# Softmax sums by 64 columns of ones, first loads split and reordered, and a new order of steps

## The edit

`sums` multiplies by 64 columns of ones instead of 32, so that each sum appears at once on all 64 rows of its head: two products of 256 columns instead of four of 128. `collect`, `invert` and `spread` are gone; `divide` inverts 128x256 elements instead of 128x128 and multiplies straight out of `psV`. The load of the first layer's `wqkv` (768 KB) becomes three of 256 KB, and one tile of `rope` (128 KB of 384) is loaded by itself; the identity and the first weights go ahead of the own rows of `x`. The steps stand in a new order throughout, on every engine.

```diff
-    xstats.0 xroot.0 xnorm.0 fill.2 xstats.1 xroot.1 xnorm.1 fill.1 turnx.0 turnx.1 early.0 nroot.0 lanes.0
-    lanes.1 early.1 table.0 project.0 raw.0 square.0 project.1 project.2 raw.1 acopy.0 projectv.0 lengths.0
-    xstats.2 acopy.1 square.1 project.3 lengths.1 sine.0 sine.1 keep.0 root.0 cosine.0 root.1 table.1 cosine.1
+    xstats.0 xroot.0 xnorm.0 turnx.0 early.0 xstats.1 xroot.1 nroot.0 lanes.0 fill.2 project.0 project.1
+    fill.1 xnorm.1 square.0 lengths.0 turnx.1 projectv.0 raw.0 square.1 lengths.1 raw.1 lanes.1 early.1
+    project.2 table.0 sine.0 xstats.2 sine.1 keep.0 cosine.0 square.2 root.0 root.1 acopy.0 projectv.1 keep.1
...
-        ones = sb("ones", [P, QUARTER])
+        ones = sb("ones", [P, HALF])
-        rden = sb("rden", [P, P])
-        weighted = sb("weighted", [P, MICRO // 2])
+        rden = sb("rden", [P, MICRO // 2])
...
                 (x_in[:, 0:FRONT, :], x[0:FRONT * P, :].rearrange("(t p) d -> p t d", p=P), "x_front"),
+                (consts[:, 0:SHIFTS], consts_in[:, 0:SHIFTS], "ident"),
+                (wqkv_sb[:, 0, 0:INNER], wqkv[:, 0, 0:INNER], "wqk0_first"),
                 (x_in[:, FRONT:WINDOW_TILES, :], x[FRONT * P:xw, :].rearrange("(t p) d -> p t d", p=P), "x_own"),
-                (consts[:, 0:SHIFTS], consts_in[:, 0:SHIFTS], "ident"),
-                (wqkv_sb[:, 0, :], wqkv[:, 0, :], "wqkv0"),
                 (qk_scale[:, 0], scales_in[:, 0], "scales0"),
-                (rope[:, 0:TILES], rope_in[:, 0:TILES], "rope0"),
+                (rope[:, 0], rope_in[:, 0], "rope00"),
+                (wqkv_sb[:, 0, INNER:2 * INNER], wqkv[:, 0, INNER:2 * INNER], "wqk0_second"),
+                (wqkv_sb[:, 0, 2 * INNER:QKV], wqkv[:, 0, 2 * INNER:QKV], "wv0"),
+                (rope[:, 1:TILES], rope_in[:, 1:TILES], "rope0"),
                 (x_in[:, WINDOW_TILES:SLOTS, :], x[xw:, :].rearrange("(t p) d -> p t d", p=P), "x_others"),
                 (vec[:, :], vec_in, "vec"),
...
-                elif kind == "collect":
-                    act.wait_ge(a_products, (u + 1) * SLOTS)
-                    need(act, a_divided, u)
-                    act.activation(weighted[:, :], psV[:, 0:MICRO // 2], ACT.Copy).then_inc(a_weighted, 1)
...
-                elif kind == "invert":
-                    dve.wait_ge(a_sums, u + 1)
-                    need(dve, a_spread, u)
-                    DVE.reciprocal(rden[:, :], psV[:, MICRO // 2:MICRO // 2 + P]).then_inc(a_inverted, 1)
                 elif kind == "divide":
-                    dve.wait_ge(a_weighted, u + 1)
-                    dve.wait_ge(a_spread, u + 1)
+                    dve.wait_ge(a_sums, u + 1)
                     need(dve, a_linear, u // HEAD_GROUPS)
                     first = u % HEAD_GROUPS * GROUP // 2
-                    DVE.tensor_tensor(oaT[:, first:first + GROUP // 2, :], weighted[:, :], psV[:, MICRO // 2:MICRO],
+                    link(DVE.reciprocal(rden[:, :], psV[:, MICRO // 2:MICRO]))
+                    DVE.tensor_tensor(oaT[:, first:first + GROUP // 2, :], psV[:, 0:MICRO // 2], rden[:, :],
                                       ALU.mult).then_inc(a_divided, 1)
...
                 elif kind == "sums":
-                    pe.wait_ge(a_weighted, u + 1)
                     pe.wait_ge(a_joined, u + 1)
-                    for h in range(GROUP):
-                        final = PE.matmul(psV[h * QUARTER:(h + 1) * QUARTER, MICRO // 2:MICRO // 2 + P], ones[:, :],
-                                          dve_sum[:, h * P:(h + 1) * P], **one)
+                    for r in range(2):
+                        final = PE.matmul(psV[r * HALF:(r + 1) * HALF, MICRO // 2:MICRO], ones[:, :],
+                                          pair_halves(dve_sum[:, :], r), **one)
                     final.then_inc(a_sums, 1)
-                elif kind == "spread":
-                    pe.wait_ge(a_inverted, u + 1)
-                    for k in range(GROUP // 2):
-                        at = MICRO // 2 + k * P
-                        for r in range(2):
-                            row = (2 * k + r) * QUARTER
-                            final = PE.matmul(psV[r * HALF:(r + 1) * HALF, at:at + P],
-                                              ident[:, row:row + 1].to_broadcast([P, DH]), rden[:, :], **one)
-                    final.then_inc(a_spread, 1)
```

More of the change, by code:

```diff
@@ L13 @@
 SCHEDULE = [(step.split(".")[0], int(step.split(".")[1])) for step in """
-    xstats.0 xroot.0 xnorm.0 fill.2 xstats.1 xroot.1 xnorm.1 fill.1 turnx.0 turnx.1 early.0 nroot.0 lanes.0
-    lanes.1 early.1 table.0 project.0 raw.0 square.0 project.1 project.2 raw.1 acopy.0 projectv.0 lengths.0
-    xstats.2 acopy.1 square.1 project.3 lengths.1 sine.0 sine.1 keep.0 root.0 cosine.0 root.1 table.1 cosine.1
-    square.2 xroot.2 q.0 rotate.0 qsq.0 norm.0 raw.2 nroot.1 T.0 rotate.1 sine.2 raw.3 sine.3 norm.1 project.4
@@ L18 @@
[L18 to L52, removed]
@@ L53 @@
-    avalues.29 avalues.30 otanh.0 avalues.31 collect.3 mnorm.3 join.3 turnh.3 copyh.3 sums.3 invert.3 up.9
-    up.10 spread.3 gelu.9 gelu.10 gate.9 up.11 divide.3 oput.0 gelu.11 gate.10 alinear.1 gate.11 down.3
-    ystats.1 store.3 yroot.1 ynorm.1 ogain.1 otanh.1 oput.1
+    xstats.0 xroot.0 xnorm.0 turnx.0 early.0 xstats.1 xroot.1 nroot.0 lanes.0 fill.2 project.0 project.1
+    fill.1 xnorm.1 square.0 lengths.0 turnx.1 projectv.0 raw.0 square.1 lengths.1 raw.1 lanes.1 early.1
+    project.2 table.0 sine.0 xstats.2 sine.1 keep.0 cosine.0 square.2 root.0 root.1 acopy.0 projectv.1 keep.1
@@ new lines @@
+    cosine.1 raw.2 rotate.0 rotate.1 norm.0 norm.1 project.3 fill.3 xroot.2 table.1 T.0 raw.3 square.3 acopy.1
+    copyqk.0 lengths.2 T.1 copyqk.1 project.4 lengths.3 square.4 xnorm.2 scores.0 cosine.2 maximum.0 maximum.1
+    aturn.2 nroot.1 acopy.2 sine.2 exp.0 kv.0 cosine.3 rotate.2 weights.0 root.2 norm.2 root.3 exp.1 sine.3
+    weights.1 ksq.0 klen.0 kroot.0 q.0 lengths.4 table.2 qsq.0 rotate.3 raw.4 sine.4 root.4 probs.0
+    copyprobs.0 norm.3 probs.1 copyprobs.1 qlen.0 kunit.0 values.0 take.0 values.1 take.1 T.2 T.3 project.5
@@ new lines @@
+    qroot.0 copyqk.2 copyqk.3 scores.1 maximum.2 maximum.3 exp.2 exp.3 kvals.0 fill.4 output.0 residual.0
+    cosine.4 weights.2 weights.3 qunit.0 projectv.2 raw.5 square.5 kT.0 probs.2 copyprobs.2 probs.3 values.2
+    copyprobs.3 cosine.5 values.3 keep.2 qT.0 take.2 sine.5 fill.1 lengths.5 take.3 output.1 rotate.4
+    residual.1 shift.0 mstats.0 kTcopy.0 root.5 qTcopy.0 ascores.0 ascores.1 aexp.0 aexp.1 norm.4 q.1
+    ascores.2 qsq.1 ascores.3 aexp.2 T.4 mroot.0 mnorm.0 turnh.0 aexp.3 copyh.0 qlen.1 ascores.4 aexp.4
@@ new lines @@
+    ascores.5 rotate.5 qroot.1 up.0 add.1 ascores.6 copyqk.4 table.3 norm.5 aexp.5 T.5 ascores.7 qunit.1 up.1
+    aexp.6 copyqk.5 gelu.0 scores.2 gate.0 add.2 maximum.4 add.3 qT.1 gelu.1 gate.1 up.2 qTcopy.1 ascores.8
+    table.4 avalues.0 gelu.2 gate.2 aexp.7 aexp.8 avalues.1 maximum.5 down.0 avalues.2 avalues.3 add.4 exp.4
+    store.0 turnx.2 table.5 ascores.9 early.2 lanes.2 ascores.10 weights.4 project.6 probs.4 project.7 exp.5
+    weights.5 raw.6 probs.5 square.6 aexp.9 copyprobs.4 project.8 ascores.11 avalues.4 avalues.5 copyprobs.5
@@ new lines @@
+    add.5 lengths.6 add.7 square.7 values.4 cosine.6 square.8 join.0 sine.6 rotate.6 values.5 take.4 lengths.7
+    take.5 avalues.6 avalues.7 sums.0 root.6 aexp.10 aexp.11 output.2 norm.6 ascores.12 raw.7 add.9 residual.2
+    raw.8 aexp.12 T.6 copyqk.6 ascores.13 shift.1 add.10 aexp.13 divide.0 ascores.14 mstats.1 sine.7 cosine.7
+    add.11 aexp.14 projectv.3 ascores.15 cosine.8 mroot.1 mnorm.1 root.7 avalues.8 avalues.9 aexp.15 keep.3
+    avalues.10 rotate.7 ascores.16 aexp.16 ascores.17 turnh.1 rowscores.0 rowmax.0 copyh.1 rowexp.0 aexp.17
@@ new lines @@
+    ascores.18 add.12 up.3 up.4 projectv.4 rowweights.0 rowturn.0 gelu.3 avalues.11 rowcopy.0 lengths.8 gate.3
+    avalues.12 avalues.13 avalues.14 sine.8 add.13 add.15 aexp.18 rowvalues.0 up.5 norm.7 join.1 rotate.8
+    gelu.4 ascores.19 ascores.20 rowtake.0 gelu.5 gate.4 aexp.19 root.8 avalues.15 add.17 sums.1 rowoutput.0
+    gate.5 down.1 add.18 ascores.21 norm.8 aexp.20 add.19 aexp.21 store.1 T.7 turnx.3 early.3 rowresidual.0
+    lanes.3 add.20 add.21 ascores.22 T.8 copyqk.7 copyqk.8 aexp.22 project.9 square.9 divide.1 lengths.9 raw.9
@@ new lines @@
+    project.10 scores.3 keep.4 alinear.0 cosine.9 square.10 maximum.6 maximum.7 projectv.5 ascores.23 raw.10
+    exp.6 exp.7 ascores.24 ystats.0 avalues.16 avalues.17 lengths.10 weights.6 sine.9 sine.10 yroot.0
+    weights.7 cosine.10 avalues.18 aexp.23 keep.5 avalues.19 probs.6 probs.7 ascores.25 copyprobs.6
+    copyprobs.7 values.6 root.9 root.10 values.7 ynorm.0 aexp.24 avalues.20 rotate.9 ascores.26 norm.9 take.6
+    take.7 aexp.25 rotate.10 norm.10 aexp.26 add.23 T.9 copyqk.9 output.4 T.10 copyqk.10 ascores.27 aexp.27
@@ new lines @@
+    residual.4 ascores.28 shift.2 join.2 scores.4 aexp.28 mstats.2 maximum.8 add.25 mroot.2 avalues.21
```

(28 more changed lines are left out.)

## What the kernel has to compute

```python
xn = _layernorm(x)
# attention: q = layer_norm(xn) @ Wq ; k, v = layer_norm(xn) @ Wkv ; both l2-normed
sim  = einsum('bhid,bjd->bhij', q, k)
attn = softmax(sim, axis=-1)                  # its denominators are the sums of this change
out  = einsum('bhij,bjd->bhid', attn, v)
s    = layer_norm(out.reshape(b, n, h * dh) @ Wout)
# local block, twice: x = x + local_attention(rotary(l2norm(h @ wqkv))) @ wo ; x = x + geglu_mlp(x)
g    = silu(local_block(xn))
return x + s * g
```

## Where the time went without the edit

| what | value |
|---|---|
| time, median of 3 (lowest to highest) | 134.41 us (134.20 to 134.89) |
| the profiled execution: its own time | 134.48 us |
| its span, slowest core | 132.7 us (cores 130.8 to 132.7) |
| busy: TensorE / VectorE / ScalarE / GpSimd | 115.7 / 96.9 / 89.7 / 88.6 us |
| wait of TensorE, 0 to 60 us, longest | 2.3 us, for `sq` of ScalarE |
| `vec` load: size, issue to landing | 72.5 KB, 10.6 us |
| chain that ended last, shares | TensorE 48%, VectorE 18%, issue 13%, DMA 8% |
| `spread` (L1011) on the chain, two of four | 0.59 and 0.44 us |
| `sums` (L1001) on the chain, three of four | 0.35, 0.36 and 0.43 us |

### Profiler output for the unedited kernel

How to read it: one execution, slowest core, us unless ns; L and a number is a source line. 1 busy time by engine, 2 the same in 40 slices (tenths; PEclk the granted TensorE clock), 3 DMA queues, 4 the chain that set the end, 5 groups by cost and what they waited for, 6 DMA issues and landing times.

```text
span 132.7 us, 2996 instructions; the slowest of 8 cores (130.8 to 132.7 us)
## 1 busy us (share of the span) xinstructions
PE 115.7 (87%) x1004; PEld 70.8 (53%) x1004; DVE 96.9 (73%) x224; ACT 89.7 (68%) x242; POOL 88.6 (67%) x93
## 2 busy tenths in 40 slices
PE   6968397979898879999999959999999999899860
PEld 2332033464665636674566636767447856576550
DVE  1642599599999988856794798584999787646573
ACT  4033538487788959998978438579599669990720
POOL 4273998998848269993699699269999029922010
PEclk9999959999999999999999999999999999999999
DMA  7799999700000120000000000300121000000000
GB/s 82 201 279 277 256 285 312 204 27 0 0 2 5 31 48 0 5 0 0 0 5 0 0 2 12 74 0 0 35 49 40 0 5 0 0 7 0 0 20 22
DMA packets 4847, 7.58 MB, mean 57 GB/s; under 512 B 672, under 2 KB 2720, under 8 KB 4832
## 3 DMA queue, kind: packets, MB, share of 16 engines
q1 hardware_dynamic: 4832, 7.39, 21.3%
HBM read 5.82 MB, written 0.13 MB: 45 GB/s over the span
## 4 chain that ended last, share of the span: by engine, by line
PE 48%; DVE 18%; issue 13%; DMA 8%; ACT 4%; POOL 4%; SPq 2%; POOLq 0%; DVEq 0%; ACTq 0%
DMA vec<-in_vec 8%; PE psS L977 7%; PE psV L992 7%; PE psX L1057 5%; PE psY L1100 4%; PE psZ L1073 3%; DVE ss L817 3%; PE psX L1198 2%; PE psY L1120 2%; SPq L448 2%; PE psX L1208 2%; PE psZ L1131 2%; PE psY L1082 2%; PE psY L1091 2%; ACT pr L643 2%
## 5 line engine op out<-in xcount | busy, mean ns | idle before, releaser
L499 POOL TENSOR_TENSOR rn<-ss,neg_half 128x8 f32<-128x8 f32 x11 | 21.6, 1973 | 3.2 <-DVE ss L818 3.0
L529 POOL TENSOR_TENSOR pool_sum<-pool_sum,p 128x512 f32<-128x512 f32 x16 | 21.4, 1335 | 1.6
L586 ACT ACTIVATE p<-psS 128x512 f32<-128x512 f32 x32 | 18.1, 605 | 2.4 <-PE psS L977 2.3
L537 POOL TENSOR_TENSOR rot<-raw,table 128x256 f32<-128x256 f32 x22 | 16.3, 766 | 5.1 <-ACT raw L601 5.0
L977 PE MATMUL psS<-qT,kT 128*128 128x512 f16 x64 | 17.8, 380 | 0.4 <-ACT p L586 0.3
L992 PE MATMUL psV<-p,a_values 128*64 128x256 f32 x128 | 16.2, 387 | 0.1
L643 ACT ACTIVATE pr<-psY,less 128x128 f32<-128x128 f32 x40 | 14.0, 378 | 1.5 <-DVE less L838 1.5
L1057 PE MATMUL psX<-wqkv_sb,hT 128*128 128x512 f32 x16 | 9.6, 682 | 3.7 <-ACT sq L606 2.8
L992 PEld LDWEIGHTS psV<-p,a_values 128*64 128x64 f32 x128 | 8.2, 136 | 5.6 <-issue 1.9
L499 POOL TENSOR_TENSOR frs<-f_var,neg_half 128x1 f32<-128x1 f32 (+1 forms) x4 | 3.5, 883 | 10.0 <-DVE f_var L878 10.0
L833 DVE TENSOR_TENSOR rqk<-rqk,rn 128x512 f32<-128x512 f32 x11 | 9.4, 865 | 0.4
(11 more groups left out here) (176 smaller groups left out, 292.7 us busy)
## 6 DMA issues: line engine op xcount, KB each, us to landing
wqkv_sb<-in_wqkv SPq DMA_DIRECT2D x2, 768.0 KB, 9.3
v_mix<-v_own SPq DMA_DIRECT2D x11, 128.0 KB, 2.8
w_sb<-in_w SPq DMA_DIRECT2D x1, 682.0 KB, 10.7
qk_scale<-in_scales SPq DMA_DIRECT2D x2, 256.0 KB, 7.2
wo_sb<-in_wo SPq DMA_DIRECT2D x2, 256.0 KB, 10.0
rope<-in_rope SPq DMA_DIRECT2D x1, 384.0 KB, 8.7
w_sb<-in_w SPq DMA_DIRECT2D x1, 384.0 KB, 11.1
x_in<-in_x SPq DMA_DIRECT2D x2, 128.0 KB, 2.3
```

What stands on the lines that cost most here:

```text
L499: pool.tensor_tensor(dst, src, neg_half[:, 0:src.shape[1]], ALU.pow).then_inc(roots_done, 1)
L529: pool.tensor_tensor(pool_sum[:, :], before_it, p32[:, u % RING, :], ALU.add).then_inc(a_pool_added, 1)
L537: final = pool.tensor_tensor(dst[:, :, :, a:a + hd], src[:, :, :, c:c + hd], sines[:, :, :, a:a + hd], ALU.mult)
L586: act.activation(p32[:, u % RING, :], psS[:, u % 2, :], ACT.Exp, scale=ATT_SCALE).then_inc(a_exps, 1)
```

## A guess before measuring

The prediction took TensorE as the limit in the middle and the loads at the start. Spread 2.0, start 1.5 and tail 0.3 sum to 3.8 us, less a few tenths for gaps: 134.4 - 3.6 = 130.8 us, range 128.6 to 133.2.

## Timing with the edit

The kernel now needs 2.7% less time.

The changed kernel takes 131.0 us (median of 4 runs, 130.42 to 131.47); the kernel before took 134.65 us beside it (134.20 to 134.98). The ratio is 0.9734, 95% interval 0.9687 to 0.9781, so 2.7% or 3.6 us faster. The forecast was 130.8 us.

What follows compares the result with a forecast made beforehand.

Steps and rivals of the forecast that it cites:

- The spread, 2.0 us: Middle, TensorE: the spread's products go from four divisions, about 0.5 us each, saving 2.0 us of its full stretch.
- the sums beside it: Division, TensorE: the sums stream the same columns through two 64-column halves and stay near 0.4 us.
- The start, 1.5 us: Start: the wait for the squares and slow projection go, 3.2 us together, of which 1.5 us is counted as gain.
- the 0.94 us of slow projection: Start, TensorE: the pair of projections after the wait took 2.04 us against 1.10; this excess should go.
- VectorE's first product with the cosines: Start, VectorE: statistics of the last rows of `x` still come ahead of it, so it gains only some 1 us.
- The order, a few tenths lost: Whole kernel: gaps of the new order of steps may return a few tenths of a us of the gain.
- The tail, 0.3 us: Tail: copy and spread (0.38 + 0.66 us) go, 0.96 comes, less two hand-overs; perhaps 0.3 us won.
- The way to the slower side: Doubled inversions, 3.8 us of VectorE, delay TensorE and outweigh the spread's saving, start gains nothing: 136.0 us; chance of slower 0.08.

## Review

### Why the prediction was right in size and half wrong in its reasons

The main cause has two parts. TensorE has about 2 us less to do, because the products that spread the inverses over 64 rows a head are gone, four times over. And it waits about 2 us less between the attention's first scores and its last weighted values, with the steps in another order (0.5 us of it, the wait for the copied products, because that copy is gone). By the profiled runs its busy time falls from 114.4 to 112.3 us, and its idle time in that stretch from 2.56 to 0.62 us (medians of eight cores). Timed, the change went from 134.65 to 131.0 us. With products of the spread's size put back the changed kernel took 132.93 us, still 1.2 us less than the 134.17 us of the kernel before beside it: so the second part pays without the first. The first did not pay without the second: in the old order the new division made the kernel 3.6 us slower.

- **The spread, 2.0 us: right; the sums beside it were put at nothing, and cost some 0.7 us.** With products of the spread's size put back into the changed kernel, and nothing else, it took 132.93 us against 131.02 us for the same kernel without them and with the old loads: 1.9 us. Against the changed kernel with its own loads it is 2.4 us, by the ratios of both to the kernel before. The prediction had the sums stay near 0.4 us, as they stream the same columns through two halves of 64 as through four tiles of 32. A row of the kernel before (start, length, what) and one of the kernel after:

  ```profile
  114.19 0.43 PE L1001 MATMUL psV<-dve_sum,ones 128*32 128x128 f32 x8 [0.48 <-ACT weighted L591]
  ```

  ```profile
  118.79 0.60 PE L988 MATMUL psV<-dve_sum,ones 128*64 128x256 f32 x4
  ```

  From 0.43 to 0.60 us, in four groups, is an estimate of 0.7 us that the wider columns of ones cost. The Trainium skill, "TensorEngine Tiling (Array Packing)", section "When to Use Tiling", says that a stationary side of 32 columns gives fourfold and one of 64 columns twofold column tiling; the trace agrees in direction, as four products of 128 columns on 32 took less time than two of 256 on 64.

- **The start, 1.5 us: this step failed.** The prediction reasoned that the 2.27 us for which TensorE waited for the squares, and the 0.94 us of slow projection behind it, would go, and counted half of it. Both did go, but the first transpose of the queries and keys starts at 19.81 us after and 19.79 us before (medians of the cores), and VectorE's first product with the cosines, expected some 1 us earlier, at 16.53 us against 16.98. Two things were wrong. The 2.27 us were read from the slowest core alone: there three of the others waited 1.06 to 1.27 us for the squares, and four at most 0.46 us. And one wait took the place of another. The first weights landed at 6.3 us after, 9.6 before, but the own rows of `x` at 7.7 us after, 4.7 before, so TensorE's first projection waited 2.6 us for `hT`, which is made of them, and started at 9.50 us against 9.78. Seven of the eight cores showed a granted clock of 0.50 while TensorE worked in the first 20 us, against four before. With the loads of before put back the changed kernel took 131.02 us, the same; it then waited 3.0 us there for the weights. With the new loads alone the old kernel took 135.47 us, 1.0% more. So no gain of the loads is seen, and in the old order they cost. The first scores do start 1.4 us earlier (45.71 us against 47.11), but one of the two products that make the attention's queries, some 0.9 us, now comes behind them; that leaves about 0.5 us for the start, an estimate that no run times.

- **The order, a few tenths lost: wrong in sign.** The prediction took one full stretch of 15 us, 60 to 75 us, as the state of the whole middle and so saw no waits to win there. The next stretch had TensorE busy 13.67 of 15.00 us, waiting 1.3 us for `h`, the normalized input of the feed-forward part. After the change it is busy 15.00 of 15.00 us.

- **The sum met the time by luck.** An estimate from these rows is 1.9 to 2.4 us for the spread and 1.9 us for the waits of the middle, less 0.7 us for the sums: 3.1 to 3.6 us, with next to nothing from the start. The forecast of 3.6 us had 1.5 us from the start in place of the waits, and left out what the sums cost. The errors cancelled.

- **The tail, 0.3 us: right.** From the end of the last weighted values to the last result it is 7.77 us before and 7.58 us after (medians of the cores).

- **The way to the slower side was real, in the old order.** The prediction named doubled inversions in VectorE's in-order queue that would cost more than the spread saves, at 136.0 us. With the new division in the old order the kernel took 137.79 us, and 138.22 us with the division moved up to the place of the old inversion. An inversion of 1.75 us that begins 2.5 us after its sums made TensorE wait 1.3, 0.9 and 1.39 us for the result. Moved up, it left TensorE to wait 2.0 us for `h` (1.3 before) and 0.9 us for `hT` (no wait before), and idle time between the first scores and the last values rose from 2.56 to 4.73 us. The forecast treated the parts of the change as terms to add. They do not add: new division alone 3.6 us slower, new loads alone 1.3 us slower, new order with the old division put in by hand 5.4 us slower, all together 3.6 us faster.

What stays open is the order's own share: the 1.9 us of idle time are read from the traces, and the 1.2 us that were timed with the spread's products put back hold the new division and the new loads too. The one run made to time the order with the old division was spoilt by the hand-placed steps of that division.

### What to carry to other kernels

Where engines take their steps in a fixed order, work removed from the busiest engine may pay only if the list is made anew around it: in the old list the shorter division made this kernel 3.6 us slower, while in the new one putting its products back costs 1.9 us. Read every stretch of the limiting engine, not one: the 1.3 us in 75 to 90 us that looked like noise beside a full 60 to 75 us were part of what could be won. Read every core, not the slowest alone: a wait of 2.27 us on one core was at most 0.46 us on four others. And a load brought forward pushes another back; ask which row of the first steps waited for the one that is now later. Here weights 3.4 us earlier and rows 3.0 us later left the first projection within 0.3 us of where it was.

### What the runs showed of the hardware that was not expected

An inversion by VectorE of 128x128 f32 out of PSUM took 0.956 us and one of 128x256 took 1.756 us, so 6.25 ns for each further column (0.80 us over 128, worked out from the two), while the multiply of 128x256 took 0.42 us in all. A short wait of TensorE can cost a second time: in the old order with the new division moved up behind its sums, a 2.0 us wait was followed by a granted clock of 0.50, which is 1.2 of 2.4 GHz, from 80 to 82 us. The Trainium skill, "TensorE: Matmul & The Clock Gate", section "What's actually happening", says that the throttled state is the default and activity releases it; the trace agrees, as the clock fell behind the wait and was whole again from 83 us on, with TensorE busy from 79 us. The same wait of 2.0 us left the clock whole on four of the eight cores of the run.
